# A hybrid conv, attention and routed-FFN kernel: the input projection moved into another run of column tiles, and four FFN blocks started ahead of the block table

## The chip, the cores and the metric

One core of one Trainium2 chip runs the whole program in one launch. The metric is the device time of one execution in microseconds; lower is better. All tensors that matter are float32 in HBM.

## The reference

The input is 32 images of 128 channels and 32 x 32 pixels. Per image the reference computes, cut to what matters:

```python
xn   = (x - mean_c) / sqrt(var_c + eps) * ln_w + ln_b       # over the 128 channels
bcdt = conv3x3_grouped(einsum('bchw,oc->bohw', xn, w_bcdt)) # 128 -> 64 -> 64 channels
BC, dt = split(bcdt.reshape(B, 64, 1024), 2)
AB = softmax(dt + A, axis=-1) * BC
h  = einsum('bcn,bsn->bcs', x, AB)
t  = w_out @ einsum('bcs,bsn->bcn', h, BC) + x              # then tokens: (b, 1024, 128)
t  = t + attention(layernorm(t))                            # 64-wide q, k; leaky relu; layernorm of the result
u  = layernorm(t)
idx = argmax(softmax(u @ gate_w + gate_b))                  # one of 8 experts
pos = rank of the token within its expert; kept = pos < 5120
t  = t + kept * prob * (relu(u_buf[idx] @ w1 + b1) @ w2 + b2)
```

The token's place `pos` is a running count over all 32 images, in their order.

## The kernel before

**Token phase** (`token_program`). Each image ("batch" in the code) goes through a chain of steps: x_turn (tokens by channels), xs (channel statistics), bcdt (projection to 64 channels), bT_turn, conv, dt/dt_exp (softmax), cd_turn, h, hh, g, y, ts (layer norm), u1n, u1_turn, qk, v, the score passes mx (row maxima) and st (scores for the exponential), pv_first/pv (probabilities times values), ln2s/ln2n/ln2m/ln2g, u2_turn, ln3s, gate, gate_turn, pos, rowid and scatter. The order is written by hand: a table `steps` of pairs (step, batch offset) is one pass, in which up to four batches at different depths are interleaved; `head` and `tail` are the lists that fill and empty this pipeline. Each engine walks the same list, and does in each step what is its part, in order; semaphores carry the rest. So an engine's order is that of the table, and a step that is moved is moved on all five engines at once.

The projection of a batch stands in three steps. PE's `bcdt` (L1176) takes 128 pixels of the image `xs`, read with a step of two elements, as the stationary operand, and the 64 columns of `wcen` as the moving one, eight times; DVE scales the result in PSUM per pixel by `rstd` (L928) into `bT`; PE turns `bT` back (four transposes, L1183); ACT copies it into the padded image `img` (four copies, L749), which the convolution reads (L1198). The state product h (L1213) and the gate product (L1310) each run as 32-column tiles of the PE array, at two places of the pass.

At the end of the token phase the last batch has no other work beside it: ln2s to ln2g, u2_turn, the layer-norm root on POOL (ln3s, L616 to L621), gate, gate_turn, the gate's small operations on DVE (L1062 to L1078), pos (L1330 to L1341 on PE, L1090 to L1099 on DVE) and scatter (POOL writes 1024 rows of `rows` to `expert_slots` in HBM, eight indirect DMAs, L668). Then DVE computes a table (L846 to L868, 19 steps) that says for each of 71 blocks which 512 rows and which expert's weights it takes.

**Blocks** (`finish_program`). SP waits for the table, loads weights (L1422, four DMAs each) and rows (L1412); ACT normalises (`e_u`, L1517), PE turns (L1647), ACT copies (L1538), DVE splits the turned block into two parts (L1584 to L1590), PE does layer 1 in 4 x 3 products (L1661 to L1663) and layer 2 (L1671), DVE adds bias, weighs and guards (L1598 to L1617), and POOL scatters the result (L1483). `result(n)` on DVE has a slot in its middle in which the parts of block n+2 are made. Once a batch pair's results are stored, its rows come back (L1431), are turned (L1689) and stored (L1440). 24 matmuls (L1638) run ahead of the first turn.

Of the kernel before, what the change touches and what calls it, by code (L numbers as in the profile page):

```python
# [13 lines left out]
P = 128  # L14
# [28 lines left out]
FIRST = 16  # L43
WARM = 24
EARLY_WARM = {'bT_turn': 4, 'cd_turn': 10, 'h': 3, 'y': 5, 'mask': 11, 'u1_turn': 9, 'x_turn': 4, 'v': 2, ('mrow', 0): 12}
# [4 lines left out]
TABLE_STEPS = 19  # L50
# [22 lines left out]
def token_program(nc, ident, rows, slot_i, x, ln_w, ln_b, w_bcdt_t, w_gw, w_out_t, A, Wq, bq, Wk, bk, Wv, bv, gamma, beta,  # L73
                  gate_w, gate_b, w1, slots, tokens, w1parts, block_row, block_expert, sems):

    with ExitStack() as ctx:
# [8 lines left out]

        ones_bf = sb("ones_bf", [P, P], BF16)
# [32 lines left out]
        past = sb("past", [P, NSEG, NBLK])  # L119
        filled = sb("filled", [P, B // SPAN, E])  # L120
        fresh = sb("fresh", [P, B // SPAN, E])
        tri = sb("tri", [P, B // SPAN, E, E])
# [9 lines left out]
        xs = [sb(f"xs{k}", [P, N]) for k in range(2)]  # L132
        xT = sb("xT", [P, NT, C])
# [3 lines left out]
        var, negm, rstd, shift = (sb(f"{n}_x", [P, NT]) for n in ("var", "negm", "rstd", "shift"))  # L137
        vart, negmt, rstdt, shiftt = (sb(f"{n}_t", [P, NT]) for n in ("var", "negm", "rstd", "shift"))
        bT = sb("bT", [P, 2, NT, S])
        img = sb("img", [P, 2, HB, WB])  # L140
        cd = sb("cd", [P, 2, NQ])
        dts = sb("dts", [P, 8])
        dtr = sb("dtr", [P, 1])
        exT = sb("exT", [P, 2, P])
        abT = sb("abT", [P, 2, P])
        hT = sb("hT", [P, C])
        hs = sb("hs", [P, P])
        gs = sb("gs", [P, 2, C])
# [35 lines left out]
        run = sb("run", [P, 1, E])  # L184

# [23 lines left out]
        w1_parts table""".split()  # L209
# [28 lines left out]
        steps = [("t1b", 0), ("qk_lrelu", 1), (("pv", 0, 2), 0), (("mrow", 1), 0), ("mask", 1), ("qk_high", 1),  # L238
# [5 lines left out]
                 (("negmax", 0), 1), ("ln3s", -1), (("pv_first", 1, 0), 0), (("pv_first", 1, 1), 0), (("mrow", 0), 1),  # L244
# [10 lines left out]

        def batch(b):
# [3 lines left out]
        head = [(0, "x_turn"), (0, "xs"), (0, "bcdt"), (0, "bT_turn"), (0, "conv"), (0, "dt"), (0, "dt_exp"),  # L260
# [1524 lines left out]
```

## Time and profile before

| | |
|---|---|
| median of 3 runs | 2041.22 us (2039.96 to 2043.78) |
| the profiled execution | 2043.99 us, its span 2042.2 us |
| mean granted clock of TensorE | 0.978 |
| busy share of the span | PE 95%, DVE 85%, ACT 62%, POOL 51% |
| chain that ended last | PE 88%, DVE 4%, issue 2%, POOL 2%, DMA 2% |

Busy time is that of an engine's own instructions; the chain of waits is followed back from the last instruction. A row of the windows holds: start and end of the stretch, its length, then for PE, PE's weight loads, DVE, ACT and POOL the busy us with the number of instructions, then the granted clock (1.00 is 2.4 GHz), DMA share and GB/s. A row of a timeline holds: start, busy us, engine, line, operation, output<-inputs, shape, count of instructions in a row, and in brackets the idle time before and what ended it. A float32 product that is no transpose counts as two instructions of PE there.

### The profile page before, as it was taken

To read this page: it belongs to the slowest core of one execution; us is meant where nothing else is said; L and a number is where in the kernel's file an instruction comes from. 1 tells how busy PE (TensorE), PEld (TensorE's weight loads), DVE (VectorE), ACT (ScalarE), POOL (GpSimd) and SP (SyncE) were. 2 spreads that over 40 slices of the span, in tenths; PEclk is the share of its full clock that TensorE was granted. 3 is DMA by queue.
4 is the path that set the end of the run, shared out by engine and by line. 5 is a ranking of instruction groups with operands and counts; after the bars stand their busy time and mean duration, and the time that the engine had idled before them with its cause. 6 is when DMAs were issued, how large, how long until landed. Compare 5 with 4: busy or idle time off the path is not lost.

```text
span 2042.2 us, 42862 instructions
## 1 busy us (share of the span) xinstructions
PE 1944.3 (95%) x14041; PEld 1685.5 (83%) x14041; DVE 1743.4 (85%) x5645; ACT 1274.8 (62%) x2551; POOL 1035.2 (51%) x1239
## 2 busy tenths in 40 slices
PE   6889999999999999999999999999669999999996
PEld 6668888888888888888888888888459999999995
DVE  2568899999999999999899899988549999999996
ACT  2446666656656666666566665565338777777773
POOL 4122545455544555455554545454526655555554
PEclk9899999999999999999999999999879999999997
DMA  5642334323232222332232322221147788888784
GB/s 135 244 164 47 85 75 96 82 70 73 74 78 59 53 60 68 73 64 53 57 70 60 77 53 53 54 66 50 34 132 211 221 257 262 273 260 273 257 251 153
DMA packets 290958, 244.01 MB, mean 119 GB/s; under 512 B 162575, under 2 KB 242015, under 8 KB 290736
## 3 DMA queue, kind: packets, MB, share of 16 engines
q1 hardware_dynamic: 267200, 187.13, 35.0%
q0 software_dynamic: 17280, 31.84, 4.7%
q10 hardware_dynamic: 6256, 22.30, 2.9%
q8 instruction: 113, 1.85, 0.4%
q14 instruction: 109, 0.89, 0.1%
HBM read 115.92 MB, written 95.56 MB: 104 GB/s over the span
## 4 chain that ended last, share of the span: by engine, by line
PE 88%; DVE 4%; issue 2%; POOL 2%; DMA 2%; ACT 1%; SPq 0%; POOLq 0%; ACTq 0%; DVEq 0%
PE e_yp L1671 12%; PE pvp L1292 10%; PE pvp L1298 10%; PE mxp L1145 6%; PE stp L1264 6%; PE stp L1266 5%; PE work L1198 5%; PE work L1128 4%; PE e_hp L1661 3%; PE e_hp L1662 3%; PE e_hp L1663 3%; PE work L1176 3%; PE work L1252 3%; PE work L1240 3%; PE e_tp L1647 2%
## 5 line engine op out<-in xcount | busy, mean ns | idle before, releaser
L1483 POOL DMA_INDIRECT token_rows<-res x284 | 303.9, 1070 | 229.2 <-DVE res L1617 159.7
L668 POOL DMA_INDIRECT expert_slots<-rows,slot_i x256 | 326.0, 1273 | 99.1 <-issue 91.3
L905 DVE TENSOR_REDUCE mxs<-mxp 128x1 f32<-128x512 f32 x512 | 338.0, 680 | 32.9 <-PE mxp L1145 32.2
L801 ACT ACTIVATE pT<-stp 128x512 f32<-128x512 f32 x512 | 288.2, 597 | 94.3 <-PE stp L1266 86.6
L1671 PEld LDWEIGHTS e_yp<-w2s,hid 128*128 128x128 f32 x2272 | 293.6, 191 | 19.5 <-ACT hid L1546 0.3
L1671 PE MATMUL e_yp<-w2s,hid 128*128 128x128 f32 x2272 | 299.6, 275 | 0.0
L1292 PEld LDWEIGHTS pvp<-va,pT 128*128 128x128 f32 x2048 | 251.5, 191 | 28.2 <-issue 15.6
L1546 ACT ACTIVATE hid<-e_hp,b1c 128x512 f32<-128x512 f32 x284 | 195.2, 687 | 115.0 <-PE e_hp L1663 107.3
L1292 PE MATMUL pvp<-va,pT 128*128 128x129 f32 x2048 | 264.2, 276 | 0.1
L1298 PE MATMUL pvp<-va,pT 128*128 128x129 f32 x2048 | 262.7, 274 | 0.0
L1298 PEld LDWEIGHTS pvp<-va,pT 128*128 128x128 f32 x2048 | 249.9, 191 | 7.2 <-issue 1.6
L1264 PE MATMUL stp<-qhl,klh 128*128 128x512 f32 x512 | 223.3, 436 | 4.6 <-DMA qhi<-nt 3.3
L1145 PE MATMUL mxp<-khi,qhi 127*128 127x512 f32 x512 | 210.7, 437 | 5.7 <-DVE mxs L905 3.5
L1266 PE MATMUL stp<-qhi,khi 128*128 128x512 f32 x512 | 202.8, 396 | 0.0
L749 ACT COPY img<-work 32x512 f32<-32x512 f32 x128 | 74.1, 579 | 167.4 <-PE work L1183 166.3
L1661 PE MATMUL e_hp<-e_up,w1p 128*128 128x512 f32 x284 | 136.2, 479 | 2.4 <-DVE e_up L1590 2.4
L1517 ACT ACTIVATE e_u<-e_rows 128x128 f32<-128x128 f32 x284 | 123.5, 486 | 10.4 <-DMA e_rows<-expert_slots 10.4
L1198 PE MATMUL work<-img,wtap 128*128 128x256 f32 x512 | 123.8, 396 | 0.0
L616 POOL TENSOR_SCALAR var<-mv_t 128x8 f32<-128x8 f32 x32 | 6.2, 194 | 229.9 <-DVE mv_t L898 229.7
L1145 PEld LDWEIGHTS mxp<-khi,qhi 127*128 127x128 f32 x512 | 92.7, 190 | 32.0 <-DVE mxs L905 15.4
L1264 PEld LDWEIGHTS stp<-qhl,klh 128*128 128x128 f32 x512 | 97.4, 190 | 24.5 <-ACT pT L801 10.2
L1198 PEld LDWEIGHTS work<-img,wtap 128*128 128x128 f32 x512 | 98.3, 197 | 20.2 <-ACT img L749 6.6
(263 smaller groups left out, 4226.6 us busy)
## 6 DMA issues: line engine op xcount, KB each, us to landing
w1p<-w_parts SPq DMA_DIRECT2D x71, 512.0 KB
expert_slots<-fill ACTq DMA_DIRECT2D x32, 660.0 KB, 4.3
e_rows<-expert_slots SPq DMA_DIRECT2D x71, 264.0 KB, 2.8
w2s<-in_w SPq DMA_DIRECT2D x71, 256.0 KB
xs<-in_x SPq DMA_DIRECT2D x64, 256.0 KB, 4.8
token_rows<-rows SPq DMA_DIRECT2D x32, 512.0 KB, 4.9
f_rows<-token_rows SPq DMA_DIRECT2D x32, 512.0 KB, 6.4
out<-f_cols SPq DMA_DIRECT2D x32, 512.0 KB, 7.4
```

Source lines behind the costliest of these rows:

```text
L668: g.indirect_dma_start(out=slots, out_offset=bass.IndirectOffsetOnAxis(ap=slot_i[k][:, t:t + 1], axis=0), in_=rows[k][:, t, :], in_offset= ...
L801: a.activation(pT[j][:, kt, :], stp[kt % 2][:], ACT.Exp).then_inc(s["exp_ready"], 1)
L905: v.reduce_max(mxs[:, qt, n % 2:n % 2 + 1], mxp[n % 2][:], AX).then_inc(s["mx_read"], 1)
L1145: mm(mxp[n % 2][:], qhi[k][0:TOP, qt * P:(qt + 1) * P], khi[k][0:TOP, (n % 2) * HALF:(n % 2 + 1) * HALF], start=True, stop=True).then_inc( ...
L1198: last = mm(work[:, h, 0:NQ], wtap[:, h, d, :], img[:, h, dr:dr + H // 2, dq:dq + W // 2], start=(d == 0), stop=(d == 3))
L1264: mm(stp[kt % 2][:], klh[k][:, kt * P:(kt + 1) * P], qhl[k][:, c * HALF:(c + 1) * HALF], start=True, stop=False)
L1266: mm(stp[kt % 2][:], khi[k][:, kt * P:(kt + 1) * P], qhi[k][:, c * HALF:(c + 1) * HALF], start=False, stop=True).then_inc(s["st_done"], 1)
L1292: mm(pvp[qt % 2][:, 0:VA], pT[c][:, kt, n * P:(n + 1) * P], va[k][:, kt, :], start=(kt == 0), stop=False)
L1298: last = mm(pvp[qt % 2][:, 0:VA], pT[c][:, kt, n * P:(n + 1) * P], va[k][:, kt, :], start=False, stop=(kt == NT - 1))
L1483: g.indirect_dma_start(out=tokens, out_offset=bass.IndirectOffsetOnAxis(ap=res[n % 2][:, q, TOKEN:TOKEN + 1].bitcast(I32), axis=0), in_=re ...
L1661: mm(hp[f][:], wh, up[n % 2][:, 0, :], start=True, stop=False)
L1671: last = mm(yp[n % 2][:, q, :], hid[f][:, q * P:(q + 1) * P], w2s[n % WBUF][:, f, :], start=(f == 0 and q == 0), stop=(f == FC - 1), skip_ ...
```

## The change

**The projection.** A function `project(b)` (L1214) takes `wcen` as the stationary operand, 32 columns at a time, and 256 pixels of `xs` (step of two elements) as the moving one: eight products on four column tiles, with the result already laid out as the convolution wants it. It runs inside step h of the batch before, directly behind the h products, and `gate_product` of the batch three earlier runs directly behind it. `rstd` is spread over 32 columns by POOL (`rwide`), turned by PE (two transposes, `turn_rstd`, in step conv) and copied by ACT (`rrow`); DVE multiplies (`bs`), and ACT copies from `bs` to `img` in a step of its own. `bT` and its four transposes are gone. `xT` is held twice; hh and g write to the other bank of `work`; the table `steps`, `head` and `tail` are new (x_turn is four batches ahead now, qk_lrelu follows in the same pass); 61 instead of 60 warm-up matmuls stand in the head; POOL's constants for the table are made with batch 1 instead of 0.

**The blocks ahead.** After batch 27, DVE picks the expert with the most rows (`fullest`, 10 small steps). Its first four blocks need no table: SP loads their weights and rows in step ln3s of batch 31, ACT and PE normalise, turn and start block 0 among the last batch's steps, and the table (22 steps now, less those four blocks) is computed behind the parts of block 1. `FIRST` goes from 16 to 18, and the loads of finished rows wait for three more results. SBUF and PSUM tiles are placed anew.

The core of the diff:

```diff
@@ token_pe
+            def project(b):
+                xv = xs[b % 2][:].rearrange("c (p j i e) -> c e p j i", p=2, j=2, e=2)
+                for h in range(2):
+                    for g in range(Q4):
+                        last = mm(work[g * S:(g + 1) * S, 0, h * NQ:(h + 1) * NQ], wcen[:, h * S:(h + 1) * S], xv[:, g // 2, g % 2],
+                                  start=True, stop=True, tile_position=(0, g * S))
+                last.then_inc(s["bcdt_done"], 1)
-                if st == "bcdt":
...
-                    own = work[:, 0, :].rearrange("p (a t u) -> p a t u", a=2, u=S)
-                    for t in range(NT):
-                        last = mm(own[:, :, t, :], xv[:, t // 2 % 2, t % 2, t // Q4], wcen[:].rearrange("c (a u) -> c a u", a=2),
-                                  start=True, stop=True)
-                if st == "bT_turn":
...
-                            last = nc.tensor.transpose(work[:, 1, (2 * h + j) * P:(2 * h + j + 1) * P],
-                                                       bT[:, h, j * Q4:(j + 1) * Q4, :].rearrange("p g u -> p (g u)"), ident[:])
                 if st == "h":
...
+                    if b < B - 1:
+                        pe.wait_ge(s["dt_sumr"], b + 1)
+                        project(b + 1)
+                    if b >= 3:
+                        gate_product(b - 3)
                 if st == "y":
                     pe.wait_ge(s["g_ready"], b + 1)
+                    pe.wait_ge(s["bs_ready"], min(b + 2, B))
                 if st == "u2_turn":
+                    if b == B - 1:
+                        pe.wait_ge(s["exp_ready"], B * 16)
+                        for _ in range(WARM):
+                            mm(stp[1][:, 0:P], ident[:], ident[:], start=True, stop=True)
+                if st == "gate" and b == B - 1:
...
+                    first_turn(pe)
+                if st == "pos" and b == B - 1:
+                    first_hidden(pe)
@@ token_dve
-                    v.tensor_tensor(bT[:], work[:, 0, :].rearrange("p (a t u) -> p a t u", a=2, u=S),
-                                    rstd[:].unsqueeze(1).unsqueeze(3).to_broadcast([P, 2, NT, S]), ALU.mult).then_inc(s["bT_ready"], 1)
+                    v.tensor_tensor(bs[:], work[:, 0, :].rearrange("p (a n) -> p a n", a=2), bc_mid(rrow[:], 2), ALU.mult)\
+                        .then_inc(s["bs_ready"], 1)
+                    if b == B - 1:
+                        first_parts(dve)
...
             passes(dve, one)
+            second_parts(dve)
             table()
@@ token_sp
                 if st == "ln3s":
+                    if b == B - 1:
+                        sp.wait_ge(s["star"], STAR_STEPS)
+                        sp.wait_ge(s["o_ready"], B * 8)
...
+                            sp.wait_ge(scattered[p], AHEAD_FROM // 2 * NT * 16)
+                        first_loads(sp)
@@ finish_program
+        def first_loads(sp):
+            load_weights(sp, 0)
+            load_rows(sp, 0)
+            load_rows(sp, 1)
+            load_weights(sp, 1)
+            load_rows(sp, 2)
+            load_rows(sp, 3)
-                wait_results(sp, min(b // SPAN * SPB + SPB + E - 1, NBLKS))
+                wait_results(sp, min(b // SPAN * SPB + SPB + E - 1 + AHEAD - 1, NBLKS))
```

PE, one equal pass, from the projection to the convolution, before (`work`, `mxp`, `stp`, `pvp` are PSUM tiles; L1145 is mx, L1292 and L1298 are pv_first and pv):

```order
L1145 MATMUL mxp<-khi,qhi 128x512
L1176 MATMUL work<-wcen,xs 128x2x32 x8
L1145 MATMUL mxp<-khi,qhi 128x512
L1292 MATMUL pvp<-va,pT 128x129 x4
L1183 MATMUL work<-ident,bT 128x128 x4
L1145 MATMUL mxp<-khi,qhi 128x512 x2
L1298 MATMUL pvp<-va,pT 128x129 x8
L1278 MATMUL mxp<-ident,nmx 4x128
L1248 MATMUL mxp<-ident,kflag 8x128
L1198 MATMUL work<-img,wtap 128x256 x8
```

The projection stood between two mx, and its transposes between parts of pv. The same engine, one equal pass of the change, around step h:

```order
L1296 MATMUL work<-ident,cd 128x128 x4
L1298 MATMUL work<-dts,same_s 128x1
L1393 MATMUL pvp<-va,pT 128x129 x4
L1373 MATMUL mxp<-ident,nmx 4x128
L1303 MATMUL work<-xT,abT 32x128 x8
L1218 MATMUL work<-xs,wcen 32x256 x8
L1210 MATMUL mxp<-u2T,gwc 32x256 x4
L1313 MATMUL work<-same_s,hT 128x128
L1415 MATMUL mxp<-ident,lgT 128x128 x2
L1387 MATMUL pvp<-va,pT 128x129 x4
L1235 MATMUL mxp<-khi,qhi 128x512
```

The h products (L1303), the projection (L1218) and the gate product (L1210) follow on each other now, and only hh (L1313) stands between the gate product and its turn (L1415), where an x_turn and two score products stood before.

PE, from the last batch's gate turn to the first block, before:

```order
L1316 MATMUL mxp<-ident,lgT 128x128 x2
L1330 MATMUL pvp<-oh_bf,before_bf 128x64 x2
L1332 MATMUL pvp<-oh_bf,ident_bf 128x2x16
L1335 MATMUL pvp<-oh_bf,upto_bf 128x4x8 x2
L1335 MATMUL pvp<-oh_bf,above_bf 128x4x8 x2
L1338 MATMUL pvp<-oh_bf,ones_bf 128x64 x4
L1341 MATMUL pvp<-oh_bf,ones_bf 128x32 x4
L1638 MATMUL e_tp<-ident 128x128 x24
L1647 MATMUL e_tp<-ident,e_u 128x128 x4
L1661 MATMUL e_hp<-e_up,w1p 128x512
```

The same place in the change (L1758 is the turn of a block, L1774 to L1776 layer 1, L1794 layer 2), the first piece from the places of batch 30, the second from the end of block 0's first two layer-1 groups:

```order
L1442 MATMUL pvp<-oh_bf,ones_bf 128x32 x4
L1758 MATMUL e_tp<-ident,e_u 128x128 x4
L1210 MATMUL mxp<-u2T,gwc 32x256 x4
L1415 MATMUL mxp<-ident,lgT 128x128 x2
L1774 MATMUL e_hp<-e_up,w1p 128x512
L1775 MATMUL e_hp<-e_up,w1p 128x512
L1776 MATMUL e_hp<-e_up,w1p 128x512
```

```order
L1776 MATMUL e_hp<-e_up,w1p 128x512
L1431 MATMUL pvp<-oh_bf,before_bf 128x64 x2
L1433 MATMUL pvp<-oh_bf,ident_bf 128x2x16
L1436 MATMUL pvp<-oh_bf,upto_bf 128x4x8 x2
L1436 MATMUL pvp<-oh_bf,above_bf 128x4x8 x2
L1439 MATMUL pvp<-oh_bf,ones_bf 128x64 x4
L1442 MATMUL pvp<-oh_bf,ones_bf 128x32 x4
L1794 MATMUL e_yp<-w2s,hid 128x128 x4
L1758 MATMUL e_tp<-ident,e_u 128x128 x4
```

Block 0's turn and half of its layer 1 stand ahead of the last pos now; the 30 warm-up products stand ahead of the last u2_turn.

DVE behind the last batch's places in the change (L1695 to L1701 are a block's parts, L903 is the table's first step):

```order
L1160 TENSOR_SCALAR r<-r 128x8
L1163 COPY snap<-run 128x8
L1166 TENSOR_TENSOR slot_i<-r 128x8
L1695 TENSOR_SCALAR e_uh<-e_uT 128x512
L1700 CAST e_up<-e_uh 128x512
L1701 TENSOR_TENSOR e_up<-e_uT,e_uh 128x512
L903 TENSOR_SCALAR held<-snap 128x128
L904 TENSOR_TENSOR pT<-held,level 128x1280
L906 TENSOR_REDUCE filled<-pT 128x128
L907 TENSOR_TENSOR filled<-filled,ahead_oh 128x128
```

Before, the table followed on the places, and the parts of blocks 0 and 1 on the table; now those of block 0 stand ahead of the last gate chain and those of block 1 here, and the first half of block 0's result follows on the table.

## Rows read from the trace of the kernel before

**Rows 1.** Windows: the 20 passes, the boundary, the blocks (columns as told under the profile).
```profile
333.53:1193.57 860.04, 859.08 (x6361) 732.26 (x6361) 783.03 (x2939) 547.84 (x1121) 451.87 (x560) 1.00 0.29 67
1457.40:1513.64 56.24, 17.88 (x109) 14.47 (x105) 22.90 (x85) 10.81 (x25) 22.70 (x24) 0.61 0.31 86
1513.64:2016.50 502.86, 502.86 (x3610) 463.79 (x3611) 457.87 (x867) 386.02 (x727) 295.64 (x276) 1.00 0.79 244
```

**Rows 2.** Timeline of PE, one pass: start us, busy us, instruction.
```profile
719.72 3.73 PE L1198 MATMUL work<-img,wtap 128*128 128x256 f32 x16
723.28 1.05 PE L1292 MATMUL pvp<-va,pT 128*128 128x129 f32 x8
...
738.73 0.64 PE L1310 MATMUL mxp<-u2T,gwc 128*32 128x256 f32 x8
739.29 1.23 PE L1128 MATMUL work<-ident,xs 128*128 128x128 f32 x8
...
756.61 1.99 PE L1176 MATMUL work<-wcen,xs 128*128 128x64 f32 x16
758.40 0.48 PE L1145 MATMUL mxp<-khi,qhi 127*128 127x512 f32 x1
...
759.61 0.60 PE L1183 MATMUL work<-ident,bT 128*128 128x128 f32 x4
759.97 0.71 PE L1145 MATMUL mxp<-khi,qhi 127*128 127x512 f32 x2
```

**Rows 3.** Waits of DVE in the 20 passes: us in total, times, longest.
```profile
DVE mxs L905 <- PE mxp L1145: 19.3, 40, 0.6
...
DVE rb L1062 <- PE mxp L1316: 1.1, 2, 0.6
```

**Rows 4.** Groups by line: busy us, mean ns, then idle before and its releasers.
```profile
L668 POOL DMA_INDIRECT expert_slots<-rows,slot_i x256 | 326.0, 1273 | 99.1 <-issue 91.3 <-DVE slot_i L1099 7.8
...
L1128 PEld LDWEIGHTS work<-ident,xs 128*128 128x128 f32 x256 | 34.1, 210 | 10.7 <-issue 10.4
...
L1128 PEld LDWEIGHTS work<-ident,u 128*128 128x128 f32 x256 | 29.6, 141 | 5.0 <-ACT u L708 1.5
...
L813 ACT COPY lgT<-mxp 128x256 f32<-128x256 f32 x32 | 11.9, 373 | 46.1 <-PE mxp L1310 46.1
```

**Rows 5.** Timeline of PE at the boundary.
```profile
1468.00 1.97 PE L1128 MATMUL work<-ident,rows 128*128 128x128 f32 x8 [10.38 <-DVE rows L1043]
...
1479.96 0.29 PE L1330 MATMUL pvp<-oh_bf,before_bf 128*128 128x64 bf16 x2 [7.06 <-DVE oh_bf L1076]
...
1524.01 0.48 PE L1661 MATMUL e_hp<-e_up,w1p 128*128 128x512 f32 x1
```

**Rows 6.** Timeline of DVE at the boundary.
```profile
1469.66 0.64 DVE L898 BATCH_NORM_AGGREGATE mv_t<-bn_t 128x2 f32<-128x6 f32 x8
...
1482.14 0.23 DVE L846 TENSOR_SCALAR held<-snap 128x128 f32<-128x128 f32 x1
...
1491.99 0.15 DVE L868 CAST block_expert<-blk 128x1 int32<-128x1 f32 x1
...
1519.15 0.69 DVE L1598 TENSOR_TENSOR yb<-e_yp,b2r 128x512 f32<-128x512 f32 x1 [2.71 <-issue]
...
1522.68 0.68 DVE L1590 TENSOR_TENSOR e_up<-e_uT,e_uh 128x512 fp32r<-128x512 f32 x1
```

**Rows 7.** Timeline of POOL at the boundary.
```profile
1473.97 0.19 POOL L616 TENSOR_SCALAR var<-mv_t 128x8 f32<-128x8 f32 x1
```

**Rows 8.** Chain of waits at the boundary: start us, us, what.
```profile
1493.44 5.12 DMA expert_slots<-rows,slot_i
1499.37 3.83 DMA e_rows<-expert_slots
```

**Rows 9.** Timeline of SP's queue at the boundary: weights of blocks 0 and 1.
```profile
1493.18 0.37 SPq L1422 DMA_DIRECT2D w1p<-w_parts  x1
...
1495.97 0.34 SPq L1422 DMA_DIRECT2D w1p<-w_parts  x1
```

More of the change, by code:

```diff
@@ L49 @@
 W1_FIRST = 4
-TABLE_STEPS = 19
+TABLE_STEPS = 22
+AHEAD = 4
+AHEAD_FROM = 28
+STAR_STEPS = 10
 NO_TOKEN = 1 << 24
@@ L738, in one @@
                     normalise(o[k], o[k], rstd3, shift3, j, s["o_rstd"], b, s["on_ready"])
-                if st == "bT_turn":
-                    act.wait_ge(s["bT_turned"], b + 1)
+                    if b == B - 1 and j == 3:
+                        act.wait_ge(s["o_ready"], B * 8)
+                        first_norm(act)
+                if st == "bcdt" and first:
+                    act.wait_ge(s["r_turned"], 1)
+                    a.copy(rrow[:], work[:, 1, NQ:2 * NQ]).then_inc(s["rrow_ready"], 1)
+                if st == "img":
+                    act.wait_ge(s["bs_ready"], b + 1)
                     if first:
@@ L756, in one @@
                         act.wait_ge(s["conv_bias_ready"], 1)
+                    if first:
+                        act.wait_ge(s["r_turned"], 2)
                     a.activation(cd[:, 0, :], work[:, 0, 0:NQ], ACT.Identity, bias=cconv[:, 0:1])
+                    if b < B - 1:
+                        act.wait_ge(s["bs_ready"], b + 1)
+                        a.copy(rrow[:], work[:, 0, NQ:2 * NQ]).then_inc(s["rrow_ready"], 1)
                 if st == "dt_exp":
@@ L772, in one @@
                         own = slice(g * S, (g + 1) * S)
-                        last = a.activation(gs[own, g % 2, :], work[own, 0, 0:C], ACT.Identity, scale=dtr[own, :])
+                        last = a.activation(gs[own, g % 2, :], work[own, 1, 0:C], ACT.Identity, scale=dtr[own, :])
                     last.then_inc(s["g_ready"], 1)
@@ L964, in one @@
                         .then_inc(s["abT_ready"], 1)
+                    dve.wait_ge(s["dt_sum"], b + 1)
+                    if not first:
+                        dve.wait_ge(s["g_ready"], b)
+                    v.reciprocal(dtr[:], work[:, 0, 256:257]).then_inc(s["dt_sumr"], 1)
                 if st == "h":
@@ L1130, in turn, with turn_rstd, gate_product @@
                         last.then_inc(done, 1)
+            def turn_rstd(bank):
+                for j in range(2):
+                    last = nc.tensor.transpose(work[:, bank, (2 + j) * P:(3 + j) * P],
+                                               rwide[:, j * Q4:(j + 1) * Q4, :].rearrange("p g u -> p (g u)"), ident[:])
+                last.then_inc(s["r_turned"], 1)
+            def gate_product(b):
+                pe.wait_ge(s["u2T_ready"], b + 1)
+                pe.wait_ge(s["nt_ready"], min(b * 2 + 5, 2 * B))
+                for j in range(Q4):
+                    last = mm(mxp[0][j * S:(j + 1) * S, 0:2 * P], gwc[:], u2T[:, j * 2 * P:(j + 1) * 2 * P],
+                              start=True, stop=True, tile_position=(0, j * S))
+                last.then_inc(s["gate_done"], 1)
+            def project(b):
[5 more added lines that the diff above has]
+                last.then_inc(s["bcdt_done"], 1)
             def mx(b, k, c, n):
@@ L1148, in one @@
             def one(st, b, m, k):
-                if b == (1 if st == "x_turn" else 0):
-                    for _ in range(EARLY_WARM.get(st, 0)):
+                if b <= 2:
+                    for _ in range(EARLY_WARM.get((b, st), 0)):
                         mm(stp[1][:, 0:P], ident[:], ident[:], start=True, stop=True)
@@ L1208, in one @@
                     last.then_inc(s["cd_turned"], 1)
+                    mm(work[:, 0, 256:257], same_s[:], dts[:, 4:5], start=True, stop=True).then_inc(s["dt_sum"], 1)
                 if st == "h":
@@ L1632, in finish_dve, with turn, layer1 @@
                     evict(x, v.tensor_copy, dve)
+        def turn(pe, n):
+            if n >= NBLKS:
+                return
+            pe.wait_ge(s["e_u_ready"], n + 1)
+            if n >= 1:
+                pe.wait_ge(s["e_uT_ready"], n)
+            for q in range(G):
+                last = nc.tensor.transpose(tp[0][:, q * P:(q + 1) * P], u[:, q, :], ident[:])
+            last.then_inc(s["e_turned"], 1)
+        def layer1(pe, n, f):
+            mm = nc.tensor.matmul
+            if n >= NBLKS:
+                return
+            if f == 0:
+                wait_weights(pe, n)
+                pe.wait_ge(s["e_u_parts"], n * 3 + 3)
+            if n >= 1:
+                pe.wait_ge(s["e_hid_ready"], n * FC + (f + 1 - FC))
+            wh, wl = (w1p[n % WBUF][:, part, f * P:(f + 1) * P] for part in range(2))
+            mm(hp[f][:], wh, up[n % 2][:, 0, :], start=True, stop=False)
+            mm(hp[f][:], wh, up[n % 2][:, 1, :], start=False, stop=False)
+            mm(hp[f][:], wl, up[n % 2][:, 0, :], start=False, stop=True).then_inc(s["e_hid_done"], 1)
@@ L1634, in finish_pe, with first_turn, first_hidden @@
+        def first_turn(pe):
+            turn(pe, 0)
+        def first_hidden(pe):
+            layer1(pe, 0, 0)
+            layer1(pe, 0, 1)
         def finish_pe(pe):
             mm = nc.tensor.matmul
-            pe.wait_ge(phase_ends["table"], TABLE_STEPS)
-            for _ in range(WARM):
-                mm(tp[1][:, 0:P], ident[:], ident[:], start=True, stop=True)
-            def turn(n):
-                if n >= NBLKS:
-                    return
-                pe.wait_ge(s["e_u_ready"], n + 1)
-                if n >= 1:
-                    pe.wait_ge(s["e_uT_ready"], n)
-                for q in range(G):
-                    last = nc.tensor.transpose(tp[0][:, q * P:(q + 1) * P], u[:, q, :], ident[:])
-                last.then_inc(s["e_turned"], 1)
```

489 lines of the change are left out of this document (258 added, 231 removed), and 363 rows, old and new, of tables (head, steps, tail).

## The prediction

> **What bounds the kernel now.** I read the windows first, then PE's timeline of one pass, the waits, and last the boundary between tokens and blocks engine by engine. In the 20 equal passes PE is busy 859.08 of 860.04 us, at the full 2.4 GHz (granted clock 1.00): 43.0 us a pass, with nothing between [rows 1]. So in this stage time is won only by taking work off PE, and only as long as no other engine then makes PE wait. The nearest is DVE: 783.03 / 20 = 39.2 us busy a pass. The six rows of its waits, from the first to the last shown, sum to 51.2 us, 2.6 a pass [rows 3]; 43.0 - 2.6 = 40.4 us is then what DVE needs, the small gaps inside its own chains included. The blocks are PE-bound too: 502.86 of 502.86 us [rows 1]. Between them lie 56.2 us in which PE works 17.9 and is granted 0.61, nearer to 1.2 GHz than to 2.4: nothing is bound by an engine there, one chain of single steps is. The two halves of the change aim at these two places, and they don't touch: the sum is of a term per pass and a term at the boundary.
>
> **The projection, per batch.** Removed from PE: the projection, 16 instructions, from 756.61 to 758.40 = 1.79 us, and four transposes, 759.61 to 759.97 = 0.36 us [rows 2]. Added: two transposes of the spread `rstd`, half of that, 0.18 us; and the new projection, 16 instructions of 256 columns. The nearest rows for it: the convolution's 16 of 256 columns without column tiles take 719.72 to 723.28 = 3.56 us, 0.2225 each; the gate product's eight on four column tiles take 738.73 to 739.29 = 0.56 us [rows 2], where two rounds of 0.2225 would be 0.445. So four tiles run beside each other, and 0.11 us goes with entering and leaving that form. Four rounds are 0.89 us, and since h, projection and gate product are one run now, the gate product's 0.11 falls away. That is the value I take: the gate product is the same form, 32 x 256. Its moving operand lies packed, that of the projection with a step of two elements, for which rows show a price on the other operand: weight loads of `xs` take 210 ns, those of `u` 141 [rows 4]. At that ratio, 1.49, the projection is 1.33 us; without any overlap of tiles it is 3.56. Sum for PE: -1.79 - 0.36 + 0.18 + 0.89 - 0.11 = **-1.19 us**, -0.75 with the ratio.
>
> The Trainium skill (SBUF — State Buffer, Specifications (TRN2)) says that SBUF keeps full rate as long as two accesses fall in a 16-byte line, which float32 with a step of two still does: by it the step costs nothing and the sum is -1.19; the loads of `xs` at 210 against 141 ns speak against it, and by them it is -0.75.
>
> What comes back as waits. The gate product's result must be copied by ACT before the turn: 373 ns [rows 4]. Before, an x_turn and two score products lay between; now only hh. I put 0.3 us a pass on it (0 if hh covers it, 0.45 with the semaphores); pv_first, mx and g stand behind it on PE. x_turn, one batch further ahead, is off the path. y now waits for DVE's `bs`, which must have read the bank that y writes; between the projection and y stand g, a pv and two score products, so at nothing, unless DVE is behind. On DVE `bs` replaces `bT`, both 512 columns out of PSUM: nothing. ACT gains one copy of 256 columns and reads its image copies from SBUF; POOL exchanges two small operations for a spread; both have a third or more of the pass free. So 43.0 - 1.19 + 0.3 = **42.1 us a pass**, 0.9 saved, and DVE's 40.4 still fits. The pipeline's filling and emptying keep this order too; I count 29 of 32 batches, since the first projection and the last batches' steps lie open: **-26 us** (0.3 to 1.2 a batch: -9 to -35). The head's later constants, its reordered warm-ups and the ten small steps of the expert's choice I put at nothing: they lie beside other work, and at the worst a us or two is lost there.
>
> **The blocks ahead, at the boundary.** I count from T0 = 1457.6, where PE stops (1468.00 less its idle 10.38) [rows 5]. Before, the first layer-1 product of block 2 starts at 1524.01 [rows 5], T0 + 66.4; from there on both kernels run their blocks alike, so the gain is read at that instruction.
> - u2_turn stays at T0 + 10.4. SP's weights of one block take 1495.97 - 1493.18 = 2.8 us to issue [rows 9], the rows 3.8 to land [rows 8]: about T0 + 7, under the layer norm. So block 0 is turned about T0 + 12, and its parts are made while DVE would have waited.
> - POOL's root for the last batch started at 1473.97 [rows 7], behind the scatter of batch 30, though its input was there at 1469.66 + 0.64 = 1470.30 [rows 6]. It now goes ahead of that scatter: 3.7 us. The last pos moves from 1479.96 [rows 5] to 1476.3 = T0 + 18.7, the table's start at the earliest from 1482.14 to T0 + 20.8.
> - The parts of block 1 stand ahead of the table, and need its turn, which on PE stands behind pos and the first layer 2. At half clock that is near T0 + 22, and the parts end near T0 + 23.5. A table that waits here delays everything behind it on DVE.
> - The table took 1482.14 to 1492.14 [rows 6], 10.0 us; three small steps more make 10.9: T0 + 34.4.
> - Block 2's parts lie in the middle of block 0's result: from 1519.15 to 1523.36 [rows 6] is 4.2 us. So T0 + 38.6, against T0 + 66.4: 27.8 gained; I take **-27**.
>
> What is late next: the rows of block 4, the first from the table. They need the scatter of batch 31. POOL does two scatters of eight, at 1.27 us [rows 4] each 10.2 us, from T0 + 15.2: the last is issued near T0 + 35.6 and lands 5.1 us later, and the rows 3.8 after that [rows 8], T0 + 44.5. A block takes some 7 us (502.86 us for 70 of them and 55 output turns), so block 4 is due near T0 + 47: in time by two or three. With that margin gone, and blocks 0 and 1 at half clock, the gain could be 18; with the table's wait shorter, 32.
>
> At the end, three more results are awaited before finished rows are fetched, and two more output turns are left: 0 to +2 us (eight transposes took 1.97 at half clock [rows 5]); at the tail's last load they are hidden, so 0.
>
> **Sum:** -26 - 27 = -53 us. The profiled execution took 2043.99 us, 1.8 over its span and 2.8 over the median of the runs; against the median of 2041.2 it makes **1988 us**. The likeliest case's own range, 0.6 to 1.2 us a batch and 22 to 31 at the boundary, is 1975 to 2002.
>
> **Rivals.**
> 1. *DVE or ACT becomes the bound.* The passes end at 42.7, because DVE's 40.4 us run in order and each wait of PE for it (mx, `bs`, abT) is longer with less slack. For: DVE has only 1.7 us left at 42.1, and its mx reads already sit on PE's heels. Against: it waits 2.6 us now. -0.3 x 29 = -9: 2041 - 9 - 27 = 2005. [...] Chance 0.2.
> 2. *The floor is reached.* hh covers the gate copy: 1.19 x 29 = -35, 1979. Chance 0.13.
> 3. *The boundary gives less*: block 4 or the half clock take back 9 or more: 1997 or later. Chance 0.13.
> 4. *The blocks don't start ahead*: their loads wait for something that comes no sooner than the table. 2015. Chance 0.03.
> 5. *Slower: the tiles don't overlap on the stepped operand.* The projection is then 3.56 instead of 0.89: +2.67 - 0.9 = +1.8 a batch, +51, less 27: 2065. It decides from 0.89 + 0.9 + 27 / 29 = 2.7 us for one projection. Against: the gate product's overlap; for: only that no row shows a stepped moving operand on column tiles. Chance 0.04.
>
> **Chances and range.** The forecast holds 0.47. About 0.2%, 4 us, is what a measurement of this kernel can tell from no change. Cases 1 to 4 and the forecast are all faster by more than that, so faster 0.94 (a little is left for a loss that none of them names), same 0.02, slower 0.04. For eight in ten the range takes in the floor, the forecast, the weaker boundary and the DVE case: 1970 to 2013.
>
> **What would show it.** Right: passes of 42.0 to 42.2 us with PE still busy throughout; the projection near 0.9 us between h and the gate product; the wait of gate_turn for the gate copy at 0.2 to 0.4 us; block 2's first layer-1 product near 38.6 us behind PE's stop. Wrong: PE waits for DVE's mx reads or `bs` in every pass (case 1); a projection over 1.3 us; a second pause of PE before block 4.

## The result, and the profile after

The changed kernel takes **2019.91 us** (median of 4 runs, 2016.94 to 2022.80) against 2040.59 us of the kernel before in the same series (4 runs, 2038.57 to 2043.78): ratio 0.9896, 95% interval 0.9883 to 0.9908. It is 1.0% faster; 1988 us and at the highest 2013 were forecast. The profiled execution took 2016.94 us, its span 2015.2 us, at a mean granted clock of 0.986. All stretches below are of profiled executions; lines are those of each kernel's own source, and the after numbers are those of the diff above.

From the page after, the busy times and the chain that ended last by engine and by line:

```profile
PE 1904.8 (95%) x13991; PEld 1636.3 (81%) x13991; DVE 1750.9 (87%) x5657; ACT 1287.9 (64%) x2583; POOL 1002.6 (50%) x1207
...
PE 63%; DVE 15%; ACT 9%; DMA 5%; issue 5%; SPq 2%; POOL 1%; ACTq 0%; DVEq 0%; POOLq 0%
PE e_yp L1794 13%; PE work L1284 5%; PE pvp L1393 5%; PE pvp L1387 4%; PE stp L1359 4%; DMA qhi<-nt 4%; PE stp L1361 4%; PE mxp L1235 4%; PE e_hp L1774 3%; ACT u L730 3%; PE e_hp L1775 3%; PE e_hp L1776 3%; PE work L1196 3%; DVE mxs L966 3%; ACT img L777 2%
```

PE's busy time fell by 39.5 us (1944.3 before), but its share of the chain fell from 88% to 63%, and a copy named `qhi<-nt` now has 4% of the chain. So work was taken off PE as meant, and PE is no longer what ends the passes.

**Where the time went.** Three rows cut each span in the same three parts: POOL's root of the last ln2s (its input comes with the end of the equal work), the first layer-1 product of block 2, and the end. Before, block 2 started at 1524.01 [rows 5]. The root in POOL's timeline before, the same after, and PE's timeline after:

```profile
1459.83 0.20 POOL L616 TENSOR_SCALAR var<-mv_o 128x8 f32<-128x8 f32 x1 [7.23 <-DVE mv_o L898]
```

```profile
1457.58 0.20 POOL L629 TENSOR_SCALAR var<-mv_o 128x8 f32<-128x8 f32 x1 [1.59 <-DVE mv_o L959]
```

```profile
1474.29 0.23 PE L1431 MATMUL pvp<-oh_bf,before_bf 128*128 128x64 bf16 x2 [0.63 <-DVE oh_bf L1141]
...
1494.23 0.76 PE L1774 MATMUL e_hp<-e_up,w1p 128*128 128x512 f32 x1 [7.65 <-issue]
...
1505.98 0.60 PE L1758 MATMUL e_tp<-ident,e_u 128*128 128x128 f32 x4
```

| part of the span, us | before | after | difference | forecast |
|---|---|---|---|---|
| tokens, up to the last ln2s root | 1459.83 | 1457.58 | -2.25 | -26 |
| boundary, to block 2's first layer 1 | 64.18 | 36.65 | -27.53 | -27 |
| from there to the end | 518.19 | 520.97 | +2.78 | 0 |
| span | 2042.2 | 2015.2 | -27.0 | -53 |

The boundary did what was forecast. The token phase gave almost nothing, and that is 23.8 of the 26.0 us missed.

Windows of 13 equal passes after, between the starts of two convolutions, and PE's waits in them (in total, times, longest):

```profile
588.41:1156.27 567.86, 545.31 (x4111) 458.37 (x4110) 508.55 (x1905) 361.52 (x742) 265.77 (x351) 1.00 0.29 62
```

```profile
PE stp L1359 <- DMA qhi<-nt: 19.0, 13, 1.7
PE work L1196 <- ACT u L730: 2.5, 12, 0.5
```

A pass takes 567.86 / 13 = 43.7 us where [rows 1] has 43.0. PE is idle 22.55 us in the 13 passes, 1.7 a pass. Of that, 19.0 us, 1.5 in every pass, is one wait: the first score product (st, L1359 and L1361) waits for the copy of the row maxima `nt` into `qhi`. In the 20 passes before, all of PE's idle time together was 0.96 us. The earlier equal passes are slower still: over the 20 passes from batch 6's convolution (276.83) to batch 26's (1156.27) it is 44.0 us a pass.

SP's queue at that place (each row is an issue), after and then before:

```profile
709.82 0.52 SPq L517 DMA_DIRECT2D qhl<-qkh  x1
710.40 0.58 SPq L518 DMA_DIRECT2D klh<-qkh  x1
711.03 0.66 SPq L533 DMA_DIRECT2D qhi<-nt  x1
711.79 1.25 SPq L528 DMA_DIRECT2D khi<-kt  x1
```

```profile
721.31 0.66 SPq L529 DMA_DIRECT2D qhi<-nt  x1
722.42 0.68 SPq L524 DMA_DIRECT2D khi<-kt  x1
723.21 0.53 SPq L513 DMA_DIRECT2D qhl<-qkh  x1
723.78 0.59 SPq L514 DMA_DIRECT2D klh<-qkh  x1
```

The order is turned round. The two copies of step qk_high carry 256 KB each, that of the row maxima (mrow) 2 KB, that of the mask row 4 KB. In the new table `qk_high` for batch offset 2 is the last step but one of a pass, and `mrow` and `mask` are the first two of the next, so SP issues the two big copies ahead of the two small ones. Before, it was the other way. The chain of waits through this place after, PE's and DVE's timelines there:

```profile
709.82 0.52 SPq L517
...
710.40 0.58 SPq L518
...
711.03 3.57 DMA qhi<-nt
```

```profile
711.33 1.95 PE L1347 MATMUL work<-wv_s,u1T 128*128 128x128 f32 x16
714.65 0.50 PE L1359 MATMUL stp<-qhl,klh 128*128 128x512 f32 x1 [1.37 <-DMA qhi<-nt]
```

```profile
709.71 0.27 DVE L1056 CAST nt<-mxp 4x128 fp32r<-4x128 f32 x1
```

The same place before, DVE and PE:

```profile
721.01 0.27 DVE L993 CAST nt<-mxp 4x128 fp32r<-4x128 f32 x1
```

```profile
724.09 0.47 PE L1264 MATMUL stp<-qhl,klh 128*128 128x512 f32 x1
```

Before, DVE had `nt` ready at 721.28 and the copy was issued 0.03 us later. PE came to the score product at 724.09, 2.81 us after `nt` was ready and 2.78 us after the issue, and waited for nothing.

After, `nt` is ready at 709.98. PE has done v's 16 products at 713.28, 3.30 us later, so it does not come sooner than before. What is late is the copy: it is issued 1.05 us after `nt` was ready, behind the two big issues, and takes 3.57 us to land, at least 0.8 us more than before. Together that is 4.62 us against PE's 3.30, and the difference of 1.32 us is nearly all of PE's wait of 1.37.

The Trainium skill (DMA: Bandwidth & Descriptors, Queues, rings and completion order) says that SP's DMAs share one ring on each DMA engine, and that each engine takes its descriptors in ring order. The trace agrees: 3.57 us behind two 256 KB copies against at most 2.78 ahead of them.

The new projection, in PE's timeline of the same pass:

```profile
728.55 0.65 PE L1303 MATMUL work<-xT,abT 128*32 128x128 f32 x16
729.01 1.10 PE L1218 MATMUL work<-xs,wcen 128*32 128x256 f32 x16
729.92 0.62 PE L1210 MATMUL mxp<-u2T,gwc 128*32 128x256 f32 x8
730.47 0.49 PE L1313 MATMUL work<-same_s,hT 128*128 128x128 f32 x2
731.02 0.44 PE L1415 MATMUL mxp<-ident,lgT 128*128 128x128 f32 x2
```

From 729.01 to 729.92 it is 0.91 us (0.89 forecast). The turn (L1415) waits for ACT's copy of the gate product, as forecast: in the 13 passes its weight load on PE waits 3.4 us for it, 0.26 a pass.

```profile
PEld mxp L1415 <- ACT lgT L848: 3.4, 13, 0.3
```

### The profile page after: what moved, and what is told of

The parts are those of the page before. It is cut to its first block, busy times and chain, and to the rows that moved or that the text cites. A ratio compares the mean times of both kernels' runs of the same rounds, so it can differ in the third digit from the quotient of the medians.

```text
span 2015.2 us, 42877 instructions
## 1 busy us (share of the span) xinstructions
PE 1904.8 (95%) x13991; PEld 1636.3 (81%) x13991; DVE 1750.9 (87%) x5657; ACT 1287.9 (64%) x2583; POOL 1002.6 (50%) x1207
## 4 chain that ended last, share of the span: by engine, by line
PE 63%; DVE 15%; ACT 9%; DMA 5%; issue 5%; SPq 2%; POOL 1%; ACTq 0%; DVEq 0%; POOLq 0%
PE e_yp L1794 13%; PE work L1284 5%; PE pvp L1393 5%; PE pvp L1387 4%; PE stp L1359 4%; DMA qhi<-nt 4%; PE stp L1361 4%; PE mxp L1235 4%; PE e_hp L1774 3%; ACT u L730 3%; PE e_hp L1775 3%; PE e_hp L1776 3%; PE work L1196 3%; DVE mxs L966 3%; ACT img L777 2%
## 5 line engine op out<-in xcount | busy, mean ns | idle before, releaser
L690 POOL DMA_INDIRECT expert_slots<-rows,slot_i x256 | 290.4, 1135 | 92.8 <-issue 89.0
L1794 PEld LDWEIGHTS e_yp<-w2s,hid 128*128 128x128 f32 x2272 | 293.7, 192 | 19.5
L1794 PE MATMUL e_yp<-w2s,hid 128*128 128x128 f32 x2272 | 299.7, 275 | 0.0
L1387 PEld LDWEIGHTS pvp<-va,pT 128*128 128x128 f32 x2048 | 259.4, 192 | 20.2 <-issue 8.6
L1387 PE MATMUL pvp<-va,pT 128*128 128x129 f32 x2048 | 272.0, 275 | 1.1 <-ACT pT L834 0.7
L1393 PE MATMUL pvp<-va,pT 128*128 128x129 f32 x2048 | 269.1, 275 | 0.0
L1359 PE MATMUL stp<-qhl,klh 128*128 128x512 f32 x512 | 225.8, 441 | 38.5 <-DMA qhi<-nt 37.1
L1393 PEld LDWEIGHTS pvp<-va,pT 128*128 128x128 f32 x2048 | 252.2, 191 | 8.0 <-issue 2.5
L1235 PE MATMUL mxp<-khi,qhi 127*128 127x512 f32 x512 | 220.2, 454 | 10.7 <-DVE mxs L966 7.3
L629 POOL TENSOR_SCALAR var_t<-mv_t 128x8 f32<-128x8 f32 x32 | 6.3, 197 | 425.4 <-DVE mv_t L959 425.4
L1361 PE MATMUL stp<-qhi,khi 128*128 128x512 f32 x512 | 202.8, 396 | 0.0
L1359 PEld LDWEIGHTS stp<-qhl,klh 128*128 128x128 f32 x512 | 97.2, 190 | 58.5 <-DMA qhi<-nt 41.7
L1774 PE MATMUL e_hp<-e_up,w1p 128*128 128x512 f32 x284 | 136.8, 482 | 8.1 <-issue 7.7
L1284 PE MATMUL work<-img,wtap 128*128 128x256 f32 x512 | 117.5, 382 | 1.4 <-ACT img L777 1.4
L730 ACT ACTIVATE u<-t,shift_t,rstd_t 128x128 f32<-128x128 f32 x256 | 103.0, 481 | 18.4 <-POOL shift_t L634 16.2
L1775 PE MATMUL e_hp<-e_up,w1p 128*128 128x512 f32 x284 | 112.2, 395 | 0.0
```

What stands on the lines that cost most here:

```text
L690: g.indirect_dma_start(out=slots, out_offset=bass.IndirectOffsetOnAxis(ap=slot_i[k][:, t:t + 1], axis=0), in_=rows[k][:, t, :], in_offset= ...
L1235: mm(mxp[n % 2][:], qhi[k][0:TOP, qt * P:(qt + 1) * P], khi[k][0:TOP, (n % 2) * HALF:(n % 2 + 1) * HALF], start=True, stop=True).then_inc( ...
L1284: last = mm(work[:, h, 0:NQ], wtap[:, h, d, :], img[:, h, dr:dr + H // 2, dq:dq + W // 2], start=(d == 0), stop=(d == 3))
L1359: mm(stp[kt % 2][:], klh[k][:, kt * P:(kt + 1) * P], qhl[k][:, c * HALF:(c + 1) * HALF], start=True, stop=False)
L1361: mm(stp[kt % 2][:], khi[k][:, kt * P:(kt + 1) * P], qhi[k][:, c * HALF:(c + 1) * HALF], start=False, stop=True).then_inc(s["st_done"], 1)
L1387: mm(pvp[qt % 2][:, 0:VA], pT[c][:, kt, n * P:(n + 1) * P], va[k][:, kt, :], start=(kt == 0), stop=False)
```

## The experiments

Each ratio is against the kernel before, run in the same series; e1, e3, e5 and e6 shared one series (before 2044.33 us), e2, e7, e8 and e9 another (2043.01 us).

**e1: only SP's order.** In the equal passes, SP issues the two copies of qk_high behind those of the row maxima and the mask; nothing else moves.

```diff
-                if st == "qk_high":
+                if st == "qk_high" and not 6 <= b <= B - 6:
+                    high(b, k)
...
                 if st == "mask":
...
+                    if 6 <= b <= B - 6:
+                        high(b, k)
```

> Only SP's queue is changed: in the equal passes the two 256 KB copies of the high parts (qhl, klh) are issued behind the row maxima's and the mask's, so that the 2 KB copy of the row maxima goes first. Queue theory (PE's wait of 1.5 us a pass for qhi<-nt comes from standing and sharing behind those two): the wait is gone in the 20 equal passes, the period falls from 43.7 to 42.0 to 42.3, the whole to 1985 to 1995 us. DVE theory (DVE and ACT are the bound of the new order, the DMA wait is only where it shows): another wait takes its place, the period stays over 43.3, the whole over 2010.

Measured: 1981.15 us (1980.70 to 1983.36), ratio 0.9700 (0.9684 to 0.9716). Against the change's 0.9896 that is 2.0%, some 40 us, a little more than expected. Its SP queue, PE's timeline, the window of the same 13 passes, and PE's only wait from 550 to 1110 us:

```profile
691.26 0.67 SPq L537 DMA_DIRECT2D qhi<-nt  x1
692.04 0.68 SPq L530 DMA_DIRECT2D khi<-kt  x1
692.82 0.53 SPq L504 DMA_DIRECT2D qhl<-qkh  x1
693.40 0.59 SPq L505 DMA_DIRECT2D klh<-qkh  x1
```

```profile
692.58 1.95 PE L1351 MATMUL work<-wv_s,u1T 128*128 128x128 f32 x16
694.28 0.48 PE L1363 MATMUL stp<-qhl,klh 128*128 128x512 f32 x1
```

```profile
572.91:1118.98 546.07, 542.50 (x4111) 458.15 (x4110) 504.67 (x1905) 361.62 (x742) 277.57 (x352) 1.00 0.30 64
```

```profile
PE work L1200 <- ACT u L734: 2.7, 13, 0.5
```

The wait for `qhi` is gone, and the pass is 546.07 / 13 = 42.0 us; over the 20 passes it is (1118.98 - 277.38) / 20 = 42.1. The st product starts 3.02 us after the issue of `qhi<-nt`, behind the same work of PE as in the change, and without a wait: SP's order is the cause.

**e2: the table's order.** The same, but the step itself is moved behind `mask` in the table, on all five engines.

```diff
-        steps = [(('mrow', 1), 0), ('mask', 1), ('ln2m', -1), (('pv', 0, 1), 0), ('ln2g', -1), (('pv_first', 0, 2), 0),
+        steps = [(('mrow', 1), 0), ('mask', 1), ('qk_high', 1), ('ln2m', -1), (('pv', 0, 1), 0), ('ln2g', -1), (('pv_first', 0, 2), 0),
...
-                 (('pv', 0, 0), 1), ('qk_high', 2), (('pv_first', 0, 1), 1)]
+                 (('pv', 0, 0), 1), (('pv_first', 0, 1), 1)]
...
```

> The changed kernel with the step qk_high moved behind mrow and mask in the table of the equal passes, so on every engine and not on SP alone. Queue theory: the 2 KB copy of the row maxima goes first here too, its wait on PE is gone. But DVE's split (0.7 us) and ACT's two casts (2.1 us) of the high parts come later as well, and the first mx waits for them: a new wait of 0 to 1 us a pass, 1981 to 2002 us. If the order on SP were not the cause: 2012 or more.

Measured: 1982.25 us (1980.53 to 1984.36), ratio 0.9705 (0.9685 to 0.9726): no different from e1. One place in the table is the loss.

**e3: the gate turn one step later.** e1, with `gate_turn` behind `pv_first`, to hide the 0.3 us wait for the gate copy.

```diff
-                 ('t1b', 0), ('gate_turn', -1), (('pv_first', 1, 0), 0), (('mx', 1, 0), 1), ('g', 2), (('pv', 1, 0), 0),
+                 ('t1b', 0), (('pv_first', 1, 0), 0), ('gate_turn', -1), (('mx', 1, 0), 1), ('g', 2), (('pv', 1, 0), 0),
```

> As the run before, and gate_turn stands behind the next pv_first, so that 0.9 us of PE work cover ACT's copy of the gate product. Queue theory: PE is the bound once the DMA is in time, so its 0.3 us a pass are gained on top: 6 to 9 us below the run before, period 41.7 to 42.0. DVE theory: nothing, within 3 us of the run before.

Measured: 1988.27 us (1987.21 to 1989.13), ratio 0.9729 (0.9713 to 0.9746): 7 us slower than e1, where a gain was expected. PE's wait in the passes, and ACT's timeline:

```profile
PE work L1328 <- ACT gs L810: 6.8, 14, 0.7
```

```profile
717.72 0.26 ACT L855 ACTIVATE eg<-lg 128x64 f32<-128x64 f32 x1 [2.17 <-DVE lg L1135]
717.88 1.46 ACT L810 ACTIVATE gs<-work,dtr 32x128 f32<-32x128 f32 x4
```

ACT works in order. Its exponential for the gate (`eg`) waits for DVE, DVE for the turn; `gs`, which PE's y needs, stands behind `eg`. A later turn makes `gs` later. PE now waits for `gs`, 0.5 us a pass, in place of the gate copy and `u`.

**e5: a second multiply on DVE.** e1, with the product `bs` made twice each batch (the first into a tile that nobody reads): one more instruction of 0.69 us a pass, just where DVE follows the projection.

```diff
+                    v.tensor_tensor(spare[:], work[:, 0, :].rearrange("p (a n) -> p a n", a=2), bc_mid(rrow[:], 2), ALU.mult)
                     v.tensor_tensor(bs[:], work[:, 0, :].rearrange("p (a n) -> p a n", a=2), bc_mid(rrow[:], 2), ALU.mult)\
```

> As the first run, with the product bs computed twice on DVE, once into a spare buffer (0.69 us more of DVE per batch, nothing else). Queue theory: DVE has 1.6 us a pass to spare at a period of 42.1, so the time rises by 0 to 6 us. DVE theory: every pass grows by 0.69, 20 us over the first run.

Measured: 1983.74 us (1982.46 to 1986.74), ratio 0.9714 (0.9697 to 0.9730), 2.6 us above e1 with intervals that overlap. DVE's busy time rises by 0.41 us a pass (510.02 us in 13 passes against 504.67), less than 0.69, as instructions of DVE that follow each other overlap in part. Bound by DVE, the 20 equal passes alone would have grown by 8 us or more. But the pass stays at (1120.97 - 278.92) / 20 = 42.1 us. DVE has room left at 42 us a pass.

**e6: other cover instead.** The change as it was, SP's order too, with the first two score products moved behind mx and a `pv_first`.

```diff
-                 ('v', 1), (('st', 1, 0), 0), (('st', 1, 1), 0), (('mx', 0, 0), 1), (('pv_first', 0, 3), 0),
-                 (('mx', 0, 1), 1), ('u2_turn', -1), (('st', 1, 2), 0), ('qk_low', 1), (('mx', 0, 2), 1),
+                 ('v', 1), (('mx', 0, 0), 1), (('pv_first', 0, 3), 0),
+                 (('mx', 0, 1), 1), (('st', 1, 0), 0), (('st', 1, 1), 0), ('u2_turn', -1), (('st', 1, 2), 0), ('qk_low', 1), (('mx', 0, 2), 1),
```

> The changed kernel's queue order is kept; the first two score steps that wait for the row maxima stand behind mx, pv_first and mx, 1.4 us of PE work later. Queue theory: the copy lands as late as before, but PE has other work until then; the wait falls from 1.5 to 0.1 to 0.4 us a pass, the whole to 1988 to 2000. DVE theory: no change, over 2012.

Measured: 2035.53 us (2034.04 to 2037.26), ratio 0.9963 (0.9948 to 0.9977): slower than the change. The wait moved to mx:

```profile
PE mxp L1235 <- issue: 25.8, 13, 2.2
```

mx reads `khi`, whose mask row is the fourth copy in SP's queue, behind the row maxima; standing first now, it waits 2.0 us in each pass. The profile names no releaser for it ("issue"). Its other waits in the code are for ACT's casts into `qhi` and `khi` and for DVE's reads of `mxp`; where mx starts at 724.17, all of these had ended by 721.35. What is left is this copy, issued at 720.68, 3.49 us before mx starts. Cover for one small copy doesn't help while the next one is as late.

**e7: the image copies later.** e1, with step `img` behind `u1n`, to free ACT for `u`, the last wait of e1.

```diff
-                 (('pv', 1, 1), 0), (('pv_first', 1, 2), 0), ('xs', 4), ('img', 3), (('st', 0, 4), 1),
+                 (('pv', 1, 1), 0), (('pv_first', 1, 2), 0), ('xs', 4), (('st', 0, 4), 1),
...
-                 (('u1n', 2), 2), (('u1n', 3), 2), (('pv', 1, 3), 0), (('mx', 1, 4), 1), (('st', 0, 5), 1), ('ln2s', 0),
+                 (('u1n', 2), 2), (('u1n', 3), 2), ('img', 3), (('pv', 1, 3), 0), (('mx', 1, 4), 1), (('st', 0, 5), 1), ('ln2s', 0),
```

> As the first run of the SP order, with ACT's four copies into the padded image (2.5 us) behind the four u1n instead of ahead of them. PE waits 2.7 us in 13 passes for u there; if that wait is real it goes: 3 to 6 us below that run's 1981. If the copies then come too late for something else, or u is not what PE waits for: within 2 us or slower.

Measured: 2024.98 us (2023.94 to 2027.50), ratio 0.9917 (0.9896 to 0.9937): 2.2% above e1, though a small gain was expected. `u` is no wait any more, but another is:

```profile
PE stp L1363 <- ACT pT L838: 19.0, 13, 1.5
```

Four image copies of 0.6 us stand ahead of ACT's exponentials `pT` now, and the score products wait for the PSUM tile that `pT` reads. For 0.2 us a pass won, 1.5 were lost in this wait; and PE's own work took 553.69 us in 13 passes instead of 542.50, at a granted clock of 0.99 instead of 1.00, another 0.9 a pass.

**e8: the kernel before, with SP's order turned.** If the order is the cause, it must slow the old kernel too.

```diff
                 if st == "qk_high":
...
+                    if 6 <= b <= 25:
+                        row_max(b - 1, 1 - k, 1)
+                        mask_row(b, k)
...
-                if st == "mask":
+                if st == "mask" and not 6 <= b <= 25:
...
-                if isinstance(st, tuple) and st[0] == "mrow":
+                if isinstance(st, tuple) and st[0] == "mrow" and not (st[1] == 1 and 5 <= b <= 24):
```

> The kernel before, with SP's order reversed in its equal passes: the copies of the row maxima of the second half and of the mask are issued behind the two 256 KB copies of the high parts. Queue theory: the copy is issued 3 us later and takes about 1 us longer, while PE reaches the score step 2.8 us behind the old issue; the wait is 2 to 4 us a pass, 40 to 80 us slower, 2080 to 2125. Rival (the kernel before has enough work ahead of that score step, the convolution's 3.6 us, and the queue's order is no matter there): under 10 us, below 2055.

Measured: 2125.31 us (2122.94 to 2128.84), ratio 1.0408 (1.0384 to 1.0431), +82 us, just at the upper edge of what was expected. PE's waits from 500 to 1200 us:

```profile
PE stp L1270 <- DMA khi<-kt: 34.0, 14, 2.8
PE mxp L1151 <- DVE mxs L911: 10.1, 7, 1.5
```

The same four copies in the new kernel's order cost the old one 82 / 20 = 4.1 us a pass, over twice what they cost the change (1.9). The windows show why. Thirteen passes of the kernel before, the same thirteen of e8, and the stretch behind one of e8's waits (2.33 us, up to 716.58):

```profile
548.08:1107.22 559.14, 558.43 (x4135) 476.04 (x4135) 507.03 (x1906) 356.11 (x729) 293.41 (x364) 1.00 0.28 63
```

```profile
568.33:1181.12 612.79, 570.99 (x4136) 485.16 (x4135) 530.64 (x1906) 355.77 (x729) 293.53 (x364) 0.98 0.26 57
716.58:719.92 3.34, 3.34 (x9) 2.60 (x10) 1.90 (x2) 1.65 (x4) 1.91 (x1) 0.54 0.06 20
```

Per pass PE idles 3.2 us, where it idled 0.1, and is busy 1.0 us longer. The pauses are the waits for the copies, some 2.4, and waits for DVE behind them. The longer busy time is TensorE's clock: in the 3.3 us behind such a wait it was granted 0.50 to 0.73 in 11 of the 20 passes, and 1.00 in the others. Behind the change's shorter waits it stayed at 1.00 in all 13 passes of the window above. The sign is shown from both sides.

**e9: block 2's parts inside the table.** e1, with DVE making block 2's parts in the middle of the table and block 3's behind block 0's result, to break up the pause of 7.6 us at the boundary.

```diff
+                third_parts(dve)
...
-                    result(n - 1, lambda: u_parts(dve, n + 1))
+                    result(n - 1, None if n <= 2 else lambda: u_parts(dve, n + 1))
+                if n == 1:
+                    u_parts(dve, 3)
```

> As the first run of the SP order, and at the boundary the parts of block 2 are made in the middle of the table instead of behind it and in block 0's result; those of block 3 follow on block 0's result. Chain theory (DVE's list, table and half a result, ahead of those parts sets the end of the boundary, as forecast): PE's pause of 7.7 us shrinks to 1 to 3.5, 4 to 6 us below 1981. Rival (the rows of block 4, which need the last scatter, set it): the pause moves to block 4, within 2 us of 1981.

Measured: 1980.71 us (1979.46 to 1982.68), ratio 0.9700 (0.9681 to 0.9720): the same as e1. PE's pauses at the boundary, in e1 and then in e9 (the three longest from block 2 on):

```profile
1456.82 0.77 PE L1778 MATMUL e_hp<-e_up,w1p 128*128 128x512 f32 x1 [7.63 <-issue]
```

```profile
1450.29 0.47 PE L1784 MATMUL e_hp<-e_up,w1p 128*128 128x512 f32 x1 [1.07 <-issue]
...
1455.04 1.13 PE L1804 MATMUL e_yp<-w2s,hid 128*128 128x128 f32 x8 [2.22 <-DVE yb L1726]
...
1471.41 0.47 PE L1784 MATMUL e_hp<-e_up,w1p 128*128 128x512 f32 x1 [1.22 <-issue]
```

One pause of 7.63 us became five from 0.70 to 2.22 us, 5.9 in all. What DVE has to do there, the table and the first results, did not get less; that this is what spreads the pauses is argued from its list, not shown by a run of its own.

**The best version** is e1, with e2 and e9 not to be told from it: 3.0% below the kernel before, 2.0% below the change.

## Why the prediction was wrong, step by step

**The step that failed** is "What comes back as waits". It went through PE, DVE, ACT and POOL, found 0.3 us, and put the rest at nothing. SP was not among them. The new table moves `qk_high` past the pass's end, and with it two 256 KB copies past `mrow` and `mask`. The diff names no DMA there: a step near the end of one row of the table now comes ahead of the first two steps of the next pass, and SP issues in that order. The price, from e1: 42.1 us a pass instead of 44.0, and 1457.58 - 1420.28 = 37.3 us over the token phase.

**PE's sum was right.** The projection took 0.91 us, the gate wait is 0.26, and the pass that was forecast at 42.1 us is 42.1 in e1. PE's busy time in a pass fell from 42.95 [rows 1] to 542.50 / 13 = 41.73. The price that the weight loads suggested for the step of two elements (210 against 141 ns [rows 4]) doesn't hold on the moving operand: with it the projection would be 1.33 us. The Trainium skill (SBUF — State Buffer, Specifications (TRN2)), by which the step costs nothing, agrees with the 0.91 us.

**The count of 29 batches was too careful.** With SP's order mended the token phase ends 1459.83 - 1420.28 = 39.6 us earlier, where 26 were forecast. The 20 passes give 17.9 of it, 0.9 each as forecast. Before batch 6's convolution 13.2 us are won (290.58 before, 277.38 in e1), where six times 0.9 would be 5.4; most of that lies between the convolutions of batches 0 and 1, 43.4 us apart before and 32.9 in e1. Behind batch 26's the remaining 8.4 are won. Which edits of `head` and `tail` give this was not tried apart. So the forecast had two errors of opposite sign in the same term: 37 us lost on SP and 13 us of filling and emptying not counted. So it is luck that the time came out no more than 32 us above the forecast.

**The boundary was right,** 27.5 us against 27, and so were its steps. Measured from the ln2s root, T0 after is 1455.35: the last pos stands at T0 + 18.9 (18.7 forecast), block 2's first layer 1 at T0 + 38.9 (38.6). Block 4 is turned at 1505.98 without a pause ahead of it: the scatter of the last batch was in time.

**The end** was mis-sized: taken at 0, it is +2.8, the sum of three pieces. Up to block 4's turn it is +1.7 (11.75 us from 1494.23 to 1505.98; before 10.03, from 1524.01 to 1534.04): behind its pause of 7.65 us PE is granted only 0.53 for 3.87 us, the lower level, where before it had 1.00 from 1524.01 on. The forecast had the half clock for blocks 0 and 1 only.

```profile
1494.23:1498.10 3.87, 3.87 (x14) 3.43 (x15) 2.51 (x5) 1.45 (x3) 0.87 (x1) 0.53 0.55 148
```

From there to the start of the last layer-2 products it is -0.9, as two output turns fewer stand in this part. Behind that start it is +1.9 (27.4 us to the end of the span before, 29.4 after): two more turns stand there, and four loads of finished rows are left instead of two, as three more results are awaited.

**The rivals.** DVE as the bound (case 1) is refuted by e1, where SP's order alone brings the pass to the forecast, and by e5. No overlap of the tiles (case 5) is refuted by 0.91 us. The floor (case 2), blocks that don't start ahead (case 4) and a weak boundary (case 3) didn't come. What did come was a wait on a queue that none of the cases named; of "a loss that none of them names" the text gave only a little.

Two waits are left at 42.0 us a pass: `u` (0.2) and the gate copy (0.3). In e3 and e7 one step was moved against each, and each time a longer wait on ACT's list took its place.

## What to carry to other kernels

When a step moves in a table that all engines walk, go through every queue for what it passes, the DMA-issuing ones first, and across the seam from one pass to the next: a 2 KB copy on which a matmul waits must not be issued behind 512 KB that nobody needs yet. Before trusting that a wait is covered, write down for each small copy its issue, its landing and what stands between the issue and the use. Moving a step to hide 0.2 or 0.3 us on one engine can cost more than it gives when another engine's in-order list stands behind it: here 7 us in e3 and 44 in e7.

## What the runs showed of the hardware

- A 2 KB copy took 3.57 us from its issue to landing when issued directly behind two copies of 256 KB on SP's queue, and at most 2.78 us ahead of them.
- Column tiles with a moving operand read in steps of two elements ran 16 instructions of 256 columns in 0.91 us, no slower for each than the gate product, whose moving operand lies packed (0.55 for eight, 729.92 to 730.47).
- In e8, behind waits of PE of 2.3 to 2.8 us, the granted clock of the next 3.3 us was 0.50 to 0.73 in 11 of 20 passes. There the pause was not the whole price: 1.0 of the 4.1 us a pass is busy time at the lower clock.
